# Splitting the first row block into strips of 256, 256 and 512 rows, and another order of blocks, in a two-layer gated graph network

### Which function is being tuned?

```python
def _ggc(x, adj, W, wih, whh, bih, bhh):          # x (8192, 64), adj (8192, 8192), float32
    m = adj @ (x @ W)
    gi = m @ wih.T + bih
    gh = x @ whh.T + bhh
    i_r, i_z, i_n = jnp.split(gi, 3, axis=-1)
    h_r, h_z, h_n = jnp.split(gh, 3, axis=-1)
    r = jax.nn.sigmoid(i_r + h_r)
    z = jax.nn.sigmoid(i_z + h_z)
    n = jnp.tanh(i_n + r * h_n)
    return (1.0 - z) * n + z * x
h = jax.nn.relu(_ggc(x, adj, W1, wih1, whh1, bih1, bhh1))
y = jax.nn.relu(_ggc(h, adj, W2, wih2, whh2, bih2, bhh2))
return _layernorm(x + y)
```

### What was edited?

Row block 0 is made in three strips, of 256, 256 and 512 rows, where it was made in two of 512. Its first two quarters in every column block now hold all 1024 columns of the block for 256 rows each, so a strip of 256 rows takes one quarter of each column block; the gate, activation and transpose instructions of those strips have 256 columns. The three strips use the two `open` banks by turns. The orders of the phases are new: the quarters of L are 33 where they were 24, in 21 groups where there were 12, the first of them 11 quarters into the order instead of 22; the E blocks of the last phase are 16 where they were 13. The number of quarters loaded (368) and of matmul columns is the same.

```diff
 EPS = 1e-5
 RING = 11
-ROWS = [(0, (0,)), (0, (1,))] + [(q, (0, 1)) for q in range(1, NB)]
+WHOLE, PARTS = (0, HALF), ((0, HALF // 2), (HALF // 2, HALF))
+ROWS = [(0, (0,), PARTS[0]), (0, (0,), PARTS[1]), (0, (1,), WHOLE)] + [(q, (0, 1), WHOLE) for q in range(1, NB)]
+STRIPS = 3
 N1 = len(ROWS)
...
-PHASES = ["OOOOOOOD", "OOOLOLOLOLOLLDS", "OOHLOLOLOLODS", "OOHOSLOLODS", "OSOHSOODS", "OSHOSEODS", "OSHSESEOEEDS",
-          "OSHSESESEEDS", "ESHSESESEEDSES", "EEEEEHEEEEEEE"]
-AHEAD = {1: [(r, 0, (0, 1), "rz" if r % 2 else "n") for r in range(2, 8)],
-         2: [(r, 0, (2, 3), "shared" if r % 2 else "rz") for r in range(4, 8)],
-         3: [(r, 1, (0, 1), "rz") for r in range(6, 8)]}
-EARLY = {5: [(1, 2, "rz")],
-         6: [(0, 3, "rz"), (0, 4, "rz"), (2, 3, "n"), (2, 4, "n")],
-         7: [(1, 4, "rz"), (1, 5, "rz"), (3, 4, "n"), (3, 5, "n")],
-         8: [(0, 5, "open"), (2, 5, "rz"), (2, 6, "rz"), (4, 5, "n"), (4, 6, "n"), (0, 6, "rz")],
-         9: [(1, 3, "open"), (1, 6, "open"), (3, 6, "shared"), (1, 7, "open"), (3, 7, "shared"), (5, 6, "shared"),
-             (5, 7, "shared"), (2, 7, "open"), (4, 7, "shared"), (6, 7, "open"), (0, 1, "shared"),
-             (0, (2, 7), ("open", "shared"))]}
+PHASES = ["OOOOOOOD", "OOOLOOLOLDLO", "OOLOOLOLLOODLLLS", "OOHOLLOLLOOLDS", "OSLHLLOOLOODLS", "OOOHSDOS", "OOOHSDSS",
+          "OSOHESEEDSS", "OSHSSEEESEEDES", "ESSHSEDESS", "EEEEEEHEEEEEEEEE"]
+AHEAD = {1: [(5, 0, (0,), "shared"), (4, 0, (0,), "n"), (6, 0, (0,), "n"), (7, 0, (0,), "rz")],
+         2: [(1, 0, (0, 1), "n"), (2, 0, (0, 1), "rz"), (3, 0, (0, 1), "n"), (4, 0, (1,), "rz"), (5, 0, (1,), "rz"),
+             (6, 0, (1,), "n"), (7, 0, (1,), "rz")],
+         3: [(4, 0, (2, 3), "rz"), (5, 0, (2, 3), "n"), (6, 0, (2, 3), "shared"), (3, 0, (2, 3), "n"),
+             (7, 0, (2, 3), "rz")],
+         4: [(6, 1, (0, 1), "rz"), (7, 1, (2, 3), "rz"), (7, 1, (0, 1), "n"), (4, 1, (2, 3), "rz"),
+             (3, 1, (3,), "n")]}
+EARLY = {7: [(0, 3, "rz"), (2, 4, "n"), (0, 4, "rz")],
+         8: [(1, 4, "rz"), (1, 5, "rz"), (2, 3, "n"), (3, 4, "n"), (3, 5, "n"), (0, 1, "rz")],
+         9: [(0, 5, "open"), (4, 5, "n"), (0, 6, "rz")],
+         10: [(1, 3, "open"), (1, 6, "open"), (3, 6, "shared"), (1, 7, "open"), (1, 2, "open"), (3, 7, "shared"),
+              (5, 6, "shared"), (5, 7, "shared"), (4, 7, "open"), (4, 6, "open"), (6, 7, "shared"), (0, 7, "open"),
+              (0, 2, "open"), (2, 5, "shared"), (2, (6, 7), ("open", "shared"))]}
 LAST_H = "open"
...
         for kind in order:
             def place(of, c, parts, run, pair=None, held=None, span=WHOLE):
                 for n, k in enumerate(parts):
-                    if of == 0:
-                        half, jh = k // 2, k % 2
-                        tiles, on_halves = tuple(range(JH * jh, JH * jh + JH)), (half,)
+                    if of == 0 and k < 2:
+                        tiles, on_halves, columns = tuple(range(KT)), (0,), PARTS[k]
+                    elif of == 0:
+                        tiles, on_halves, columns = tuple(range(JH * (k - 2), JH * (k - 1))), (1,), WHOLE
                     else:
-                        tiles, on_halves = (2 * k, 2 * k + 1), (0, 1)
+                        tiles, on_halves, columns = (2 * k, 2 * k + 1), (0, 1), span
                     places.append(dict(kind=kind, q=of, row=row if kind in "ODS" else None, chunk=c, part=k, tiles=tiles,
-                                       halves=on_halves, span=span, run=run, pair=pair,
+                                       halves=on_halves, span=columns, again=span[0] > 0, run=run, pair=pair,
                                        held=None if held is None else held[n]))
-            mine = (0, 1, 2, 3) if q else tuple(2 * halves[0] + jh for jh in range(2))
+            mine = (0, 1, 2, 3) if q else ((0,), (1,), (2, 3))[row]
             if kind == "O":
                 place(q, chunk["O"], mine, ("O", row))
                 chunk["O"] += 1
...
                 place(q, q, mine, ("O", row), held=(0, 1, 2, 3))
             if kind == "D" and not q:
-                place(0, 0, (0, 1) if row == 0 else (3,), ("O", row), held=(0, 1) if row == 0 else (2,))
+                place(0, 0, mine[-1:], ("O", row), held=(row,))
             if kind == "S" and q:
                 parts = []
                 while not parts:
...
 def h_count(chunk, tiles):
-    return chunk + 2 if chunk or tiles[0] >= JH else 1
+    if chunk or tiles[-1] >= JH:
+        return chunk + STRIPS
+    return 1 if tiles[-1] < JH // 2 else 2
 def order_steps(units, groups, rows):
...
     def load(u):
         nonlocal load_free
-        if u.kind == "H" or u.span[0]:
+        if u.kind == "H" or u.again:
             return 0.0
         if u.n not in landed:
             was = was_in.get(u.n)
             load_free = max(load_free, 0.0 if was is None else end["unit", was]) + LOAD
-            if u.row == 0 and u.n % 2 == 0:
+            if u.row == 0:
                 load_free += X_LOAD
             landed[u.n] = load_free + LANDING
         return landed[u.n]
...
             return slice(0, P) if len(row.halves) == 2 else own(row.halves[0])
         def tile_of(u, t, h):
-            at = t * HALF if len(u.halves) == 1 else t * CH + h * HALF
+            width = u.span[1] - u.span[0]
+            at = t * width if len(u.halves) == 1 else t * CH + h * HALF + u.span[0]
             if u.held is not None:
-                return held[:, u.held, at:at + HALF]
-            return ring[:, u.load % RING, at + u.span[0]:at + u.span[1]]
+                return held[:, u.held, at:at + width]
+            return ring[:, u.load % RING, at:at + width]
+        def open_bank(index, h):
+            return open_acc[1 - h if 0 < index < STRIPS else h]
         def v_of(row):
-            return h_keep[lanes(row), row.q, span(row)] if row.layer else x_keep[lanes(row), :]
+            return h_keep[lanes(row), row.q, span(row)] if row.layer else x_keep[lanes(row), span(row)]
         def tiles(row):
...
                 if row.index:
                     act.wait_ge(gates_ready, 3 * row.index)
                 for h in row.halves:
-                    act.activation(gate_in[0:D, cols(row, h)], open_acc[h][D:P, :], ACT.Copy).then_inc(odd_kept, 1)
+                    act.activation(gate_in[0:D, cols(row, h)], open_bank(row.index, h)[D:P, span(row)], ACT.Copy).then_inc(odd_kept, 1)
             def copy_v(row):
                 if row.index:
                     act.wait_ge(gates_ready, 3 * row.index)
                 if row.layer:
-                    act.wait_ge(h_ready, row.q + 2)
+                    act.wait_ge(h_ready, row.q + STRIPS)
                 else:
                     act.wait_ge(x_keep_loaded, 16 * (row.q + 1))
                 source = h_keep[:, row.q, :] if row.layer else x_keep[:, :]
+                first, last = WHOLE if row.layer else row.span
                 for h in row.halves:
-                    done = act.activation(gate_in[D:P, h * HALF:(h + 1) * HALF], source[own(h), :], ACT.Copy)
+                    done = act.activation(gate_in[D:P, h * HALF + first:h * HALF + last], source[own(h), first:last], ACT.Copy)
                 done.then_inc(v_copied, 1)
             def sigmoid_r(row):
...
                 for h in row.halves:
                     m = gate_in[0:D, cols(row, h)]
                     if looked_ahead(row.q):
-                        ins = dve.tensor_tensor(m, open_acc[h][D:P, :], h_keep[own(h), row.q, :], ALU.add)
+                        ins = dve.tensor_tensor(m, open_bank(row.index, h)[D:P, :], h_keep[own(h), row.q, :], ALU.add)
                         if h:
                             then_next(ins)
                 if looked_ahead(row.q):
                     for h in row.halves:
                         m = gate_in[0:D, cols(row, h)]
-                        ins = dve.tensor_tensor(m, open_acc[h][0:D, :], m, ALU.add)
+                        ins = dve.tensor_tensor(m, open_bank(row.index, h)[0:D, :], m, ALU.add)
                 else:
                     for h in row.halves:
                         m = gate_in[0:D, cols(row, h)]
                         odd[0] += 1
                         dve.wait_ge(odd_kept, odd[0])
-                        ins = dve.tensor_tensor(m, open_acc[h][0:D, :], m, ALU.add)
+                        ins = dve.tensor_tensor(m, open_bank(row.index, h)[0:D, span(row)], m, ALU.add)
                 ins.then_inc(open_summed, 1)
             def ahead_summed(q):
...
                 dve.wait_ge(h_ready, row.index + 1)
                 for h in row.halves:
-                    tiles = slice(JH * h, JH * h + JH)
+                    of_strip = slice(JH * h + row.span[0] // P, JH * h + row.span[1] // P)
                     for at in range(0, P, 32):
                         for d in range(0, D, 32):
-                            done = dve.transpose(hr[at:at + 32, row.q, tiles, d:d + 32],
```

(69 more changed lines are left out.)

17 lines of the change are left out of this document (8 added, 9 removed).

### Where does the old version spend its time?

One profiled execution on the slowest core, in us unless ns is written; L12 is line 12 of the kernel. 1 busy time (PEld: TensorE's weight loads), 2 busy tenths in 40 slices (PEclk: granted clock), 3 DMA queues, 4 the chain that ended last, 5 costly groups with the idle time before them and its releaser, 6 DMA issues.

```text
span 979.2 us, 10835 instructions
## 1 busy us (share of the span) xinstructions
PE 944.3 (96%) x4468; PEld 323.0 (33%) x4468; DVE 251.8 (26%) x560; ACT 75.7 (8%) x120; POOL 66.7 (7%) x74
## 2 busy tenths in 40 slices
PE   6689999999999999999999999999999999999995
PEld 1224433333333333333333333333333333333333
DVE  0022242214122311411320124110250121436674
ACT  0020020001000100100100001000010000113331
POOL 2000000000000000000000000000000000005452
PEclk9999999999999999999999999999999999999999
DMA  9999999999999999999989999999989999999990
GB/s 364 419 421 422 421 418 421 422 421 420 421 421 422 419 422 421 419 421 422 420 350 365 391 421 420 421 419 422 421 349 371 390 421 422 422 421 420 423 410 26
DMA packets 56159, 393.11 MB, mean 401 GB/s; under 512 B 6416, under 2 KB 6960, under 8 KB 9008
## 3 DMA queue, kind: packets, MB, share of 16 engines
q1 hardware_dynamic: 54688, 388.26, 96.0%
q0 software_dynamic: 1424, 4.17, 1.1%
HBM read 390.31 MB, written 2.10 MB: 401 GB/s over the span
## 4 chain that ended last, share of the span: by engine, by line
PE 84%; DMA 13%; issue 1%; DVE 1%; SPq 1%; POOLq 0%; POOL 0%; ACT 0%; DVEq 0%
PE shared_acc L929 36%; PE open_acc L929 23%; DMA ring<-adj_t 13%; PE ni_acc L929 6%; PE nh_acc L929 5%; PE z_acc L929 5%; PE r_acc L929 5%; PE z_acc L965 2%; PE ni_acc L967 1%; PE r_acc L963 1%; DVE hr L754 0%; SPq L532 0%; PE z_acc L987 0%; DVE part L641 0%; POOLq L375 0%
## 5 line engine op out<-in xcount | busy, mean ns | idle before, releaser
L929 PE MATMUL shared_acc<-ring,hr 128*64 128x512 f32 (+1 forms) x1000 | 375.0, 579 | 0.0
L929 PE MATMUL shared_acc<-ring,xr 128*64 128x512 f32 x744 | 323.7, 592 | 1.1 <-DMA ring<-adj_t 1.1
L929 PE MATMUL open_acc<-ring,xr 128*64 128x512 f32 x896 | 209.6, 602 | 17.5 <-DMA ring<-adj_t 17.4
L929 PEld LDWEIGHTS shared_acc<-ring,xr 128*64 128x64 f32 x744 | 101.8, 137 | 202.9 <-issue 202.9
L929 PEld LDWEIGHTS shared_acc<-ring,hr 128*64 128x64 f32 x1000 | 120.0, 137 | 37.2 <-issue 35.5
L929 PEld LDWEIGHTS open_acc<-ring,xr 128*64 128x64 f32 x896 | 68.5, 139 | 148.2 <-issue 148.1
L849 POOL TENSOR_TENSOR z_gate<-z_gate,x_keep 128x512 f32<-128x512 f32 (+1 forms) x9 | 11.4, 1268 | 816.9 <-ACT z_gate L586 816.9
L579 ACT ACTIVATE r_gate<-r_acc,bias_sum 128x512 f32<-128x512 f32 (+2 forms) x18 | 11.9, 663 | 641.5 <-PE r_acc L963 641.5
L929 PE MATMUL z_acc<-ring,hr 128*64 128x512 f32 x184 | 60.0, 592 | 0.0
L929 PE MATMUL r_acc<-ring,hr 128*64 128x512 f32 x184 | 60.0, 592 | 0.0
L929 PE MATMUL open_acc<-held,xr 128*64 128x512 f32 x248 | 56.4, 594 | 2.9 <-DMA held<-adj_t 2.9
(11 more groups left out here) (101 smaller groups left out, 570.0 us busy)
## 6 DMA issues: line engine op xcount, KB each, us to landing
ring<-adj_t SPq DMA_DIRECT2D x337, 1024.0 KB, 19.5
held<-adj_t SPq DMA_DIRECT2D x31, 1024.0 KB, 18.1
xr<-x_rows SPq DMA_DIRECT2D x8, 256.0 KB, 17.7
x_keep<-x_pack POOLq DMA_DIRECT2D x8, 256.0 KB, 6.7
out<-part POOLq DMA_DIRECT2D x7, 256.0 KB, 6.7
out<-part SPq DMA_DIRECT2D x2, 128.0 KB, 2.4
part<-wih_t POOLq DMA_DIRECT2D x2, 48.0 KB, 5.7
w_gate<-whh_t POOLq DMA_DIRECT2D x2, 48.0 KB, 5.9
```

Source lines behind the costliest of these rows:

```text
L929: done = pe.matmul(pairs[pair][h][own(to), u.span[0]:u.span[1]], (hr if by_h else xr)[:, u.chunk, j, :], tile_of(u, t, h), start=(u.n, at) ...
```

### How fast was the old version?

| | before |
|---|---|
| time, median of 3 runs | 982.39 us (982.0 to 982.58) |
| profiled execution: its own time | 980.99 us |
| profiled execution: span | 979.2 us |
| PE busy | 944.3 us (96%) |
| DVE, ACT, POOL busy | 251.8, 75.7, 66.7 us |
| DMA moved | 393.11 MB, mean 401 GB/s; 421 GB/s in most slices of the page |
| loads of 1 MB quarters | 337 into the ring, 31 into the held slots |
| granted TensorE clock | 0.998 |

### What happened to the run time?

Run time stayed within half a per cent, up by 0.25%.

The changed kernel takes 983.91 us (median), the kernel before 981.56 us beside it: a ratio of 1.0025, with a 95% interval of 1.0018 to 1.0031. It is slower by 0.25%, some 2.4 us. The profiled execution of it took 985.86 us, with a span of 984.1 us, and lies 2 us above the median of its runs.

A forecast was written before the change was run, and what follows sets the result against it. Loads bound the start and end, TensorE the middle; 3 us kept from the start plus 1 us of later waits, about half taken back by end loads, leaves 2.4 us: 980.0 us, 8 chances in 10 between 976.5 and 984.5.

The forecast's parts named there:

- The start: Up to the first L: it begins at 42 us instead of 69, 21 us lost instead of 27.6, of which 3 us kept.
- the time from the start of the last phase to the last load: Last phase, from 814 us until the last load lands near 954 us instead of 956.4; TensorE would be there at 951.
- A full ring: Start of the last phase: its 64 quarters meet 11 ring slots, leaving 53 more loads that take 132 us.
- the sum: Last phase: 132 us for 53 loads, 3 for stores, up to 5 for the load in flight; last lands near 954 us.
- The strongest way to slower: Start of the last phase: ring not full, each missing quarter costs 2.49 us, two or three give 985 us; slower has 0.22.

### Why was the prediction wrong?

**Its direction failed.** It forecast 980.0 us, a gain of 2.4 us; the change cost 2.4 us. The main cause is the order of the blocks: loads stood still for 20.2 us instead of 18.0, more of the work that is light on the engine and heavy on loads lay at the end, and the last load was taken up 2.3 us later. (A load is a quarter of a block, 1 MB; the ring holds 11 of them; the last phase is what is left of layer 2 behind the last rows of h.) Loading all of the blocks takes the same time in both kernels: take from the moment at which TensorE starts on the last load (956.5 us before, 958.8 after) the time in which loads stood still (18.0 and 20.2 us by the GB/s of the slices of the profile), and 938.5 and 938.6 us remain; two other orders gave 938.7 and 939.5. So the last load came 2.3 us later although TensorE was ahead, and some 23 us of closing work hang on it. With three blocks moved out of the last phase again, and nothing else, 7.4 us of standing still and as much of the time went away.

**The start was right.** The prediction let the first quarter that is multiplied by both x and h begin at 42 us instead of 69, and the last phase at 814 us with 4 us gained; they were measured at 42.62 and 813.89 us. The gain is real, and it shows as soon as the end does not hide it: with these three blocks moved next to the stretch where the loads had stood still, strips and all else as changed, the kernel took 976.5 us beside 981.5 us of the kernel before, a ratio of 0.9952 (0.9937 to 0.9967). There the loads stood still for 12.8 us, and the last was taken up at 951.5 us.

**The step that failed is the time from the start of the last phase to the last load.** The prediction made it 140 us: with the ring full, 53 of the phase's 64 loads still to come (132 us), 3 us of stores and up to 5 us for the load under way. It measured 144.9 us. The amount was about right: in that stretch 407 GB/s were moved, 59.0 MB, which at 421 GB/s are 140.1 us. What was left out are 4.8 us in which loads did not run. Some 2.9 us of them lie at the start, from 813.9 to 830 us, with 344 GB/s: the ring was still full there, and the gates of row block 7, 2.9 us without a quarter being used up, fell into the same stretch. The other 2 us lie right before the last load is taken up (241 GB/s from 954 to 958.8 us), and the kernel before has them as well (276 GB/s from 950 to 956.5). A full ring had been taken as the best case, from which loads then run without a pause; it also means that they are standing still. Nor had the sum been tried on the kernel before: with 41 of its 52 loads to come it gives 110 us and a last load near 949 us, where the trace had 956.4. There 414 GB/s in 117.9 us leave, by estimate, only some seven quarters landed at the start of the phase. The state of the ring at one moment was guessed, where the last load's time in the kernel before and the pauses of the whole span would have given the answer.

**Beyond this, the sum looked at the last phase alone.** The prediction gained time on TensorE and asked only at the end whether loads keep up. The time of the last load counts every stretch in which loads stand still, and no later hurry of TensorE gives that back. Most of these are stretches with a full ring. The changed kernel had its longest one from 600 to 640 us, where 190 to 333 GB/s were moved while TensorE was busy all the time with blocks that take twice as long for the same load. Another 3.8 of the 20.2 us came from loads for the held slots of the diagonal, which waited up to 17.2 us for their slot and held up the loads behind them; the kernel before has hardly any of that, and no run shows what it costs at the end. The late order without the strips, 16 blocks in the last phase of the old kernel, made loads stand still for 27.0 us, put the last load at 966.6 us and took 992.5 us, a ratio of 1.0113 (1.0098 to 1.0129). So a late order alone costs 11 us on the old strips. The changed kernel, with as many late blocks, takes 8.6 us less; how much of that is the strips, the earlier quarters of L or the order in between was not separated.

**That the loads set the end is shown, not only argued.** With half of each of the last 24 loads left out, and order and matmuls as changed, TensorE's waits for them were gone, it started on the last quarter near 951.3 us and the kernel took 975.4 us, 8.5 us less than the changed kernel. The prediction had put TensorE alone there at 951 us, which was right as well.

**The clock was not in the sum.** The prediction carried the kernel before's tail over as it stood. In the profiled execution the part behind the last load took 25.3 us instead of 22.7. Between 948 and 954 us TensorE was busy for 2.5 of 6 us, and from 954 to 960 us its granted clock was 0.50, which is 1.2 GHz, and 0.56 to 964 us; the 24 records from 960.8 us on took 4.03 us, where they took 2.59 us in the kernel before, at 2.4 GHz. The Trainium skill, on the page "TensorE: Matmul & The Clock Gate", section "HAM oscillation — how this bites in real kernels", describes a kernel whose waits for DMA bring the clock to half its rate; this trace agrees, with the 0.50 just named. Of the changed kernel's 18 runs, the three with a mean clock of 0.991 took 985.8 us on average and the seven with 0.995 or more 983.3 us. With TensorE kept busy in the waits, by added matmuls whose sums nothing reads, the clock stayed at 1.00 in the profiled execution, but the time was 983.4 us, a ratio of 1.0016 (1.0007 to 1.0025) to the kernel before, against 1.0025 (1.0018 to 1.0031) for the changed kernel. The intervals overlap: the clock is a part of the profiled execution's time, and how much of the median's 2.4 us it is stays open.

**The strongest way to slower was the one that came.** The prediction named a last load that comes too late, with 985 us, and gave 0.22 to all that is slower (at its own 2.49 us a quarter two missing quarters give 985 us, three would give 987.5). Its reason, too few full slots at the start of the phase, was not quite it: some nine quarters of the phase had landed by then (59.0 MB moved afterwards, up to 1.8 MB of them stores, leave some 55 of the 64), about as many as the sum had allowed for. What was missing were the pauses.

### What carries over to other kernels?

Where loads and an engine are both near their limit, write down two times for any new order: the engine's, and the load's, which is the time of all loads plus every stretch in which loads stand still, on full buffers or on one slot that is not free yet; read the second from the slices in which the rate falls while the engine is busy. Try the sum on the kernel before first. Work that takes longer to load than to compute belongs where the buffers are full, next to the work that takes long to compute, and not at the end. A gain at the start reaches the end only if the loads can be earlier too.

### What did the runs show of the hardware?

Of matmuls with 64 output partitions, 12 records of 256 columns took 1.29 us where they went by turns into the lower and the upper half of a bank, and 11 took 2.37 us where they followed one another into the lower half. The Trainium skill, on the page "TensorE: Matmul & The Clock Gate", section "Part 3: Packing small matmuls — row/col tiling", says that small matmuls at different tile positions, the column of which comes from where the output starts, run concurrently. These two runs agree; in the slower one all six matmuls also wrote the same outputs, and no run separates that from the half.

The clock fell with no single wait for a load in front of it longer than 1.41 us: what came before it were three waits of 0.90, 1.41 and 1.40 us with a quarter of about 1 us between them.
